# Loading the first group of slot weights behind the sorted experts instead of ahead of the dispatch

## The diff under test

The twelve loads of group 0 leave their place ahead of the wait for `tile_expert`. They are issued behind the last two stores of the sorted experts' results, and ahead of the loop that reloads the dense experts' weights. Their data, size, queue and buffers stay the same.

```diff
             for u in range(2):
                 bias1_load(sp, u, u)
                 bias2_load(sp, u, u)
-            for q in range(QP):
-                fc1_load(sp, 0, q, 0)
-            for q in range(QP):
-                fc2_load(sp, 0, q, 0)
-
-
             sp.wait_ge(sem("tile_expert"), 1)
             ex = [expert_of(sp, u) for u in range(2)]
...
             for u in range(2):
                 sp.wait_ge(sem("y_out"), NRT + u + 1)
                 load(sp, ysorted[(NRT - 2 + u) * RT:(NRT - 1 + u) * RT], ys[:, u], f"st_sorted_{u}")
 
+            for q in range(QP):
+                fc1_load(sp, 0, q, 0)
+            for q in range(QP):
+                fc2_load(sp, 0, q, 0)
 
             with sp.Fori(0, NE // 2 - 1) as e2:
```

## What the kernel has to compute

```python
# block 0: top-1 mixture of 8 experts (192 -> 768 -> 192), only the chosen expert's result is kept
top1 = jnp.argmax(gates, axis=-1)
for e in range(8):
    y = gelu(xt @ W1[e] + b1[e]) @ W2[e] + b2[e]
    out = jnp.where((top1 == e)[:, None], y, out)
# then: a dense stage of 8 experts mixed by top-2 weights, an attention, and at the end
# block 1: 64 slots, each with weights of its own (192 -> 768 -> 192)
y = jnp.einsum('btd,bst->bsd', xn, dispatch_w)
y = gelu(jnp.einsum('sio,bsi->bso', fc1_weight, y) + fc1_bias)   # fc1_weight: 64 x 192 x 768
y = jnp.einsum('sio,bsi->bso', fc2_weight, y) + fc2_bias         # fc2_weight: 64 x 768 x 192
out = jnp.einsum('bsd,bst->btd', y, combine_w)
```

## Baseline

| | |
|---|---|
| time, median of 3 runs | 508.68 us (507.76 to 509.23) |
| the profiled execution | 511.03 us, span 509.2 us |
| PE busy | 378.5 us (74%) |
| DMA packets on the plain queue, share of 16 engines | 55.9% |
| on GpSimd's (indirect) queue | 0.8% |
| the chain that ended last | PE 44%, SyncE's queue 22%, DMA 10%, DVE 9% |

### Its profile

How to read it: one execution, slowest core, us unless ns; L and a number is a source line. 1 busy time by engine, 2 the same in 40 slices (tenths; PEclk the granted TensorE clock), 3 DMA queues, 4 the chain that set the end, 5 groups by cost and what they waited for, 6 DMA issues and landing times.

```text
span 509.2 us, 7699 instructions
## 1 busy us (share of the span) xinstructions
PE 378.5 (74%) x2746; PEld 278.9 (55%) x2746; DVE 153.7 (30%) x421; ACT 122.7 (24%) x263; POOL 88.3 (17%) x168
## 2 busy tenths in 40 slices
PE   2954552999994098999929898587999786575992
PEld 2743541767773077888727566364666455253661
DVE  1268550111112425333482674670101010000001
ACT  3120201444431042332102553323111210202010
POOL 2041132000002500000033730405211310301000
PEclk9976555899998578999977999758999797979897
DMA  8239975589980101121080000802999999999951
GB/s 212 41 76 299 418 261 149 134 232 255 245 239 25 29 11 29 40 62 31 17 342 29 1 2 16 356 2 92 418 415 415 416 413 419 408 419 410 416 229 36
DMA packets 42836, 102.57 MB, mean 201 GB/s; under 512 B 8067, under 2 KB 27251, under 8 KB 38719
## 3 DMA queue, kind: packets, MB, share of 16 engines
q1 hardware_dynamic: 41278, 101.35, 55.9%
q0 software_dynamic: 1536, 0.93, 0.8%
HBM read 98.98 MB, written 3.27 MB: 201 GB/s over the span
## 4 chain that ended last, share of the span: by engine, by line
PE 44%; SPq 22%; DMA 10%; DVE 9%; issue 5%; POOL 4%; ACT 3%; ACTq 0%; POOLq 0%; DVEq 0%
PE ps L492 39%; SPq L268 21%; DMA fc<-in_L_ffn_fc_weight 4%; DMA fc<-xsorted 3%; PE ps L501 2%; POOL xsorted L1490 1%; POOL t L1496 1%; POOL rs L1442 1%; DMA slsc<-in_L_ffn_scale 1%; PE ps L693 1%; DMA t<-ysorted,place 1%; SPq L296 1%; DMA xsorted<-t,place 1%; PE ps L674 1%; ACT fc L1296 1%
## 5 line engine op out<-in xcount | busy, mean ns | idle before, releaser
L492 PE MATMUL ps<-fc 128*111 128x192 f32 (+5 forms) x544 | 117.5, 384 | 3.5 <-DVE shared L1155 1.8
L492 PE MATMUL ps<-fc,shared 128*32 128x192 f32 (+3 forms) x1280 | 85.5, 405 | 28.3 <-DMA fc<-in_L_ffn_fc_weight 23.3
L492 PEld LDWEIGHTS ps<-fc 128*111 128x111 f32 (+5 forms) x544 | 86.9, 184 | 27.7 <-issue 5.2
L492 PEld LDWEIGHTS ps<-fc,shared 128*32 128x32 f32 (+2 forms) x1280 | 52.2, 125 | 58.6 <-issue 48.3
L492 PE MATMUL ps<-xT,fc 96*128 96x296 f32 x128 | 34.1, 420 | 0.0
L1422 ACT ACTIVATE shared<-ps 128x384 f32<-128x384 f32 x16 | 7.0, 488 | 110.5 <-PE ps L492 110.5
L501 PE MATMUL ps<-cst,t 111*96 111x111 f32 x48 | 10.3, 396 | 29.8 <-DVE t L918 25.7
L1113 DVE SCALAR_TENSOR_TENSOR a<-ps,shared,a 111x192 f32<-111x192 f32 x48 | 20.1, 418 | 37.2 <-PE ps L492 37.1
L492 PEld LDWEIGHTS ps<-xT,fc 96*128 96x128 f32 x128 | 25.3, 200 | 6.8 <-issue 0.8
L1441 POOL TENSOR_SCALAR ve<-mv 111x3 f32<-111x3 f32 x14 | 2.8, 199 | 146.2 <-DVE mv L906 145.5
L1531 POOL TENSOR_TENSOR shared<-shared,cst 111x128 f32<-111x128 f32 x48 | 17.6, 402 | 51.3 <-PE ps L841 51.3
(11 more groups left out here) (213 smaller groups left out, 464.5 us busy)
## 6 DMA issues: line engine op xcount, KB each, us to landing
fc<-in_L_ffn_fc_weight SPq DMA_DIRECT2D x32, 1152.0 KB, 16.5
fc<-in_L_ffn_fc_weight SPq DMA_DIRECT2D x64, 576.0 KB, 19.2
fc<-in_L_attn_W SPq DMA_DIRECT2D x24, 576.0 KB, 4.8
fc<-in_x SPq DMA_DIRECT2D x4, 432.0 KB, 8.1
fc<-in_L_ffn_down_w SPq DMA_DIRECT2D x8, 192.0 KB, 2.5
fc<-in_L_ffn_up_w SPq DMA_DIRECT2D x8, 192.0 KB, 2.4
xsorted<-fc SPq DMA_DIRECT2D x2, 576.0 KB, 6.0
fc<-xsorted SPq DMA_DIRECT2D x12, 96.0 KB, 2.6
```

The lines of the kernel that those rows point to most:

```text
L492: return pe.matmul(o, l, r, start=start, stop=stop, **k)
```

## A guess before measuring

The prediction took the serial chain through the last gather as the bound: from about 508.7 us if unaffected, almost nothing saved early and 5 us of gather delay passed on whole gave 513.5 us, range 509.3 to 518.5.

## Timing with the edit

Change in run time: +1.4%.

The changed kernel takes 516.5 us (513.05 to 518.86, 4 runs), the kernel before 508.96 us on the same chip: a ratio of 1.0145, interval 1.0076 to 1.0215. The profiled execution took 518.86 us, with a span of 517.0 us.

The account below looks back on a forecast made before the run.

Parts of the forecast that it names:

- The loads cost little where they stand.: In the early stage arithmetic, not a transfer, ends the stretch; removing the loads saves at most some tenths of a microsecond.
- All six gathers share the engines with the stream, and the delay goes whole into the time.: Behind the sorted experts, 9.4 MB stream until about 182 us beside six gathers; serial work behind passes on the whole delay.
- The next plain load: After the gathers, the next plain load is due only at 189.25 us and is not hit by the stream.
- Somewhat over half of the bound, 5 us.: At the last gather, the delay was estimated at 5 us, somewhat over half of 8 to 9 us.
- the case in which the gathers wait for the stream's end: At the gathers, if everything waited for the stream's end, the last would land near 183 us, 8 to 9 us late.
- Small rows alternate with long weight rows.: At the gathers, on another queue, rows of 768 bytes alternate with weight rows of 9216 and 4608 bytes.

## Review

### Why the prediction was right, and which term was too small

**The main cause.** The change makes the kernel 1.45% slower because 9.4 MB of weights now stream through the DMA engines while six gathers of sorted tokens, which everything behind them waits for, go through the same engines. The last gather lands 12.96 us after its issue where it took 4.70 us; these 8.26 us are the whole difference of the two traces (7.8 us of span, with -0.46 us elsewhere). It is shown from three sides: with the loads held until the gathers had landed the last gather took 4.49 us; with the loads put behind the dense experts it took 3.99 us and the ratio to the kernel before was 1.0002 (interval 0.9954 to 1.0050); with the early loads kept and the late stream added it took 12.67 us and the ratio was 1.0133 (1.0057 to 1.0209).

**"The loads cost little where they stand."** Right. The prediction said that arithmetic, and no transfer, ends the stretch in which they stream. From VectorE's first product of the attention there to the first scatter it takes 24.78 to 24.80 us in all eight traces, with and without the stream, and taking the stream out without putting it beside the gathers gave the ratio 1.0002, not clear of 1. The margin was small: before, the last weight packet starts at 70.25 us and the first scatter is issued at 70.68 us.

**"All six gathers share the engines with the stream, and the delay goes whole into the time."** Right. The stage behind the gathers started 8.26 us later, counted from the last gather's issue, and the router and the dense experts took 74.05 us before and 74.33 us after: nothing was given back. The next plain load, a reload for the dense experts, was not hit, as forecast: it went out at 198.69 us and the stream was through at about 188.5 us.

**"Somewhat over half of the bound, 5 us."** This is the term that was mis-sized: it measured 8.26 us, and so the time came out at 516.5 instead of 513.5 us, though inside the range. The prediction took 8 to 9 us for the case in which the gathers wait for the stream's end, at about 182 us, and split the difference. In fact the gathers do not wait for the end: the last was in at 182.2 us and the stream ran on until about 188.5 us, since the mixture moved only 287 to 328 GB/s where the weights alone move about 412. A stream that shares is also longer, so the bound was not one. The measured 8.26 us come close to it, but by another way, told next.

**"Small rows alternate with long weight rows."** Half right. After the change, while the first gather passed, some 130 weight rows of 9216 bytes went by beside its 128 packets; with the second matrix alone late it was some 130 rows of 4608 bytes. With the 4.7 MB in rows of 9216 bytes alone, the gathers landed 3.36 and 2.37 us apart; with 4.7 MB in rows of 4608 bytes, 1.80 and 1.95 us; they are issued every 1.68 us. So beside long rows the row's length, and not the bytes of the stream, sets the pace. The Trainium skill ("DMA: Bandwidth & Descriptors", section "Queues, rings and completion order") says that each DMA engine takes turns between the queues it has work for, a packet at a time; the packets and the spacing agree with it. What takes turns is not the token row of 768 bytes, though: most of a gather's packets are of 4 or 24 bytes, and the rows travel up to six in a packet. And turns are only a part. With all 9.4 MB cut into rows of 2304 bytes, the gathers on average kept the pace of their issue and were still 8.3 us in landing, 3.6 us more than alone. For the first gather 2.8 us of this lie ahead of its first packet and 0.9 us behind its last, and the first packet is as late beside rows of 9216 bytes. Why it starts late stays open.

**The clock.** In the router after the gathers TensorE stayed at the lower level (0.50 granted, 1.2 GHz) for longer than before (0.50 from 184.83 to 196 us after; before, its work began at 177.08 us and 184 to 188 us had 0.85): the chain there took 11.67 us against 9.97 us, after an idle time before its first transposes of 27.1 us against 18.8 us. It did not count in the end, since the start of the dense experts, which before fell into a short drop of the clock (0.65 granted in 4 us), after ran at the full level (2.4 GHz); their chain took 53.62 us against 55.02 us. That drop comes and goes between executions: the chain took 55.0 to 55.1 us in four of the other traces, 53.6 us in the one with the loads behind the dense experts.

**What a mended version would meet.** Holding the loads until the gathers have landed gives the gathers their time back, but only a part of the loss (509.7 us, ratio to the kernel before 1.0092, 1.0045 to 1.0139, where the change as it stands had 1.0145): the reload of the dense experts' weights then queues behind the stream, lands after 12.6 us, and TensorE waits 2.6 us for it. Whether that is all of the rest isn't shown.

### What to carry to other kernels

A prefetch that is needed much later goes where nothing on the critical path waits for a transfer, and its whole length is looked at, not only its start: here the stretch of arithmetic ahead of the scatter hid some 24 us of loads at no cost, and the stretch of gathers did not. Another issuing queue did not shield the small transfers from the large ones here. If a large load must run beside small gathers, price the gather from its lag in a mixed stretch, not from a share of the bytes.

### What the runs showed that was not expected

- 0.47 MB of gathers cost the stream far more than their bytes: from 172 to 180 us the engines were full (1.02) and moved 287 to 305 GB/s in all, against 409 GB/s when the gathers were through.
- The first gather is delayed by 3.7 us even beside rows of 2304 bytes (8.5 against 4.8 us), and the next five by about as much (8.3 to 8.9 us); the delay does not add up from gather to gather. The first packet of the first gather is late by 2.8 us of these 3.7, and by nearly the same (2.6 to 2.9 us) beside every row length.
- The last attention, in all eight traces the same code, took 57 or 60 us from the transposes ahead of it to those behind it: 59.98 us before, 59.85 us after and 59.98 us with the short rows, 56.84 to 57.37 us in the other five. The 60 us go with a granted clock of 0.83 to 0.85 in the second six microseconds and 0.72 in the fifth, the 57 us with 1.00 in both. So some 3 us of the scatter between executions go with the clock, whatever the change.
